# Same calls, another order: re-ordering every engine's program behind the first attention

## The chip, the cores and the metric

One Trainium2 chip, all 8 of its cores. Each core runs the same program on its own 16 of the 128 batches and talks to no other core. The metric is device time in microseconds (us) of the slowest core. The kernel before took 342.33 us, the median of three runs between 339.74 and 342.70.

## The reference

Input x is 128 batches x 32 tokens x 128 features; a condition vector of 64 features belongs to each batch. All is fp32. Eight stages with three skips around them:

```
x = x + L0_attn(L0_cond(x, cond))      # adapter with conditioned weights, then 16-head softmax attention with rotary tables
x = x + L0_ffn(L0_cond2(x, cond))      # modulated linear, then 8 experts + 1 shared, top 2 of 8
x = x + L1_attn(L1_cond(x, cond))      # modulated linear + attention over the 16 heads of one token + modulated linear,
                                       # then a recurrence over tokens whose 8x8 systems (h_kk + diag) q' = q are solved
x = x + L1_ffn(L1_cond2(x, cond))      # linear with weights generated per batch, then 8 experts, top 2 of 8
```

The experts are computed densely, all for every token: `h = silu(x W1) * (x W3)`, `y = h W2`, weighted by the router's `cw` and summed.

## The kernel before, in words

A core holds 512 tokens as four tiles of 128; behind the first attention two tiles make a chunk, so there are chunk 0 and chunk 1. Every engine (PE, DVE, ACT, POOL) has its own program, written out call by call, and runs it strictly in that order; semaphores carry the data dependences between engines. So the order in which the calls stand is the whole schedule: a call that waits holds up everything that stands behind it on its engine.

**The first attention** (lines 89 to 572) is a software pipeline of turns t = -2 ... 4. In turn t the softmax of tile t, the rotary step of tile t+1 and the output of tile t-1 (`pv`, `y`, `x1`) run together. In each turn there are named places (`mixing(t, "start")`, `"pv"`, `"y"`, `"oT"`, `"scores"`, `"x1"`, `"end"`, ...), and at such a place a function `beside(t, place)` puts calls of the later stages. On DVE the place "start" stands ahead of the transposes of the softmax of tile t-1 (L511), and "x1" stands ahead of the addition that makes x1 of tile t-1 (L566).

**The second phase** (lines 681 to 2406) has these calls for each chunk c:
- `f_...(c)`: modulated linear and router of the first feed-forward. Ahead of them stand the set-up calls `gates`, `styles`, `sums`, `demodulations` (DVE, a chain of nine small operations, L1705 to L1686), `key_demodulation` (PE and ACT in turns) and `softplus` (ACT; `softplus_in` and `softplus_out` on DVE).
- `units`: the experts. A unit is half an expert's hidden width: two matmuls up (L913, L914), silu on ACT, product on DVE (L1663), two matmuls down (L929); every second unit ACT scales (`expert_scale`) and POOL adds (L1532). Units 0 to 17 are the first feed-forward of chunk 0, 18 to 35 of chunk 1, 36 to 51 the second feed-forward of chunk 0, 52 to 67 of chunk 1. `units.to(n)` on an engine emits its part of all units below n, `units.finish(m)` all of mixture m and its last sums. The banks of the ups form a ring of three (`RING`): up of unit u waits for the product of unit u-3.
- `k_...(c)`: L1_cond. DVE and POOL share the two big products `k_products` (L1811, L1552) and `k_weighted` (L1848, L1559, L1564); `k_sums`, `k_max`, `k_mix` (L1860) are reductions on DVE; `k_oT`, `k_xo`, `k_y`, `k_y1`, `k_y2T` are a chain PE, DVE, PE, DVE, ACT.
- `m_...(c)`: the recurrence. `m_norms` to `m_beta_key` on DVE, `m_added` (L1925 on DVE, L1580 on POOL), `m_blocks` (ACT), `m_states` (PE, L1102), `m_keep_k`, `m_keep_v` (ACT); then the elimination on DVE: `m_pivot`, `m_column`, `m_products` (L1992), `m_differences` (L2006) for k = 0 to 7, with the lower rows on POOL (`m_eliminate`, L1596, L1599), the back substitution `m_back`, `m_out_of_above`, and `m_outputs` (L2039, L1606), `m_summed` (L2048), `m_gate`.
- `s_...(c)`: root mean square (`s_norm`, `s_norm_step`, `s_normalize` L2081), then a chain over PE and ACT, `s_ogT`, `s_x3T`, `s_t`, `s_z`, with `s_squares` (DVE, L2087), `s_rz` (POOL) and `s_zn` (ACT) behind it, and `s_znT`, `s_r1` on PE, `s_logits` (DVE, L2099), `s_weights` (DVE), `s_e1` (ACT, exponential). Units 36 and on need `s_znT(0)`, units 52 and on `s_znT(1)`.
- `generated_weights`: PE, ACT, a trip through DRAM by DMA, DVE (L1726, L1727).

## Time and profile before

| | |
|---|---|
| three runs | 339.74, 342.33, 342.70 us |
| profiled execution, slowest core | span 338.1 us (cores 332.8 to 338.1); no time of its own is printed beside the span |
| PE busy | 227.2 us, 67% |
| DVE busy | 227.3 us, 67% |
| ACT busy | 127.6 us, 38% |
| POOL busy | 107.4 us, 32% |
| mean granted TensorE clock of that core | 0.852 |

A row of the timeline reads: start in us from the beginning of the span, duration in us, engine, source line, operation, output <- input with their shapes, how many instructions are merged in the row, and in brackets how long the engine had been idle before and what ended that. L1252 is ACT's helper, which nearly all its calls of the second phase go through. Each fp32 matmul shows as two records.

### The profile page before, as it was taken

How to read it: one execution, taken by the hardware profiler on the slowest of the kernel's cores; microseconds unless marked ns; L12 is line 12 of the kernel's file. 1: busy time of each engine (PE TensorE's matmuls, PEld its weight loads, DVE VectorE, ACT ScalarE, POOL GpSimd, SP SyncE). 2: the span in 40 equal slices, each digit the busy share in tenths (PEclk: the TensorE clock that was granted, in tenths of full speed). 3: DMA queues.
4: the chain of work that ended last, by engine and by line, in shares of the span. 5: the costliest groups of instructions: out<-in, count | busy, mean ns of one | idle time of the engine just before them, and what ended most of it. 6: DMA issues, size and time to landing. Idle time of an engine off the chain costs nothing.

```text
span 338.1 us, 5321 instructions; the slowest of 8 cores (332.8 to 338.1 us)
## 1 busy us (share of the span) xinstructions
PE 227.2 (67%) x1491; PEld 175.6 (52%) x1491; DVE 227.3 (67%) x499; ACT 127.6 (38%) x274; POOL 107.4 (32%) x107
## 2 busy tenths in 40 slices
PE   1559879988999876865953700280823777899894
PEld 1223546666789745753823700050811655688794
DVE  0118798895854437698389799999979768813431
ACT  1101343444744843631543550033432232236643
POOL 4013331323111123190239171374123604103123
PEclk9999979999999979599895965576785559599999
DMA  7999910000000003000000000000000000000000
GB/s 178 300 333 253 319 39 2 10 1 4 2 0 2 0 1 61 0 0 2 0 2 0 2 0 0 0 1 1 3 0 0 0 1 0 4 0 2 16 1 17
DMA packets 7673, 13.15 MB, mean 39 GB/s; under 512 B 4071, under 2 KB 6413, under 8 KB 6877
## 3 DMA queue, kind: packets, MB, share of 16 engines
q1 hardware_dynamic: 7645, 12.82, 12.9%
q8 instruction: 13, 0.21, 0.2%
q14 instruction: 15, 0.12, 0.1%
HBM read 12.31 MB, written 0.51 MB: 38 GB/s over the span
## 4 chain that ended last, share of the span: by engine, by line
PE 35%; DVE 32%; issue 19%; ACT 6%; POOL 4%; DMA 1%; DVEq 1%; POOLq 0%; ACTq 0%; SPq 0%
PE ps L913 7%; PE ps L914 6%; PE ps L929 6%; PE ps L230 5%; DVE shared L1848 3%; DVE shared L1925 3%; DVE shared L1992 3%; ACT L1252 2%; DVE shared L458 2%; DVE shared L452 2%; DVE p_hid L1663 2%; DVE shared L1811 2%; DVE shared L511 1%; ACT p_sil L1252 1%; DMA shared<-start 1%
## 5 line engine op out<-in xcount | busy, mean ns | idle before, releaser
L1663 DVE TENSOR_TENSOR p_hid<-p_sil,ps 128x256 f32<-128x256 f32 x68 | 27.8, 417 | 48.8 <-ACT p_sil L1252 48.7
L1252 ACT ACTIVATE p_sil<-ps 128x256 f32<-128x256 f32 x68 | 25.4, 384 | 48.5 <-PE ps L914 46.2
L929 PE MATMUL ps<-w_w,p_hid 128*128 128x128 f32 x144 | 24.1, 294 | 11.6 <-DVE p_hid L1663 10.4
L929 PEld LDWEIGHTS ps<-w_w,p_hid 128*128 128x128 f32 x144 | 22.0, 204 | 17.6 <-issue 16.0
L1102 PE MATMUL ps<-shared,w_w 128*128 128x112 f32 x128 | 18.2, 311 | 18.8 <-DVE shared L1933 9.6
L1102 PEld LDWEIGHTS ps<-shared,w_w 128*128 128x128 f32 x128 | 17.7, 226 | 19.9 <-issue 19.9
L1532 POOL TENSOR_TENSOR p_acc<-p_acc,p_scaled 128x256 f32<-128x256 f32 x16 | 12.6, 787 | 44.0 <-ACT p_scaled L1252 43.6
L230 PE MATMUL ps<-shared 128*128 128x512 f32 x48 | 25.3, 660 | 1.0 <-ACT shared L358 0.8
L929 PE MATMUL ps<-w_w_dn,p_hid 128*128 128x128 f32 x128 | 20.9, 289 | 5.4 <-DVE p_hid L1663 5.4
L929 PEld LDWEIGHTS ps<-w_w_dn,p_hid 128*128 128x128 f32 x128 | 19.6, 201 | 9.2 <-issue 7.6
L952 PE MATMUL ps<-w_ident,shared 128*128 128x128 f32 x12 | 3.2, 361 | 30.9 <-DVE shared L1866 24.7
L914 PE MATMUL ps<-p_yT,w_w 128*128 128x256 f32 x72 | 23.9, 417 | 0.0
L913 PE MATMUL ps<-p_yT,w_w 128*128 128x256 f32 x72 | 23.8, 415 | 0.0
L1532 POOL TENSOR_TENSOR p_res<-p_res,p_scaled 128x256 f32<-128x256 f32 x16 | 11.6, 726 | 37.8 <-ACT p_scaled L1252 37.6
L1252 ACT ACTIVATE p_scaled<-ps,p_cw 128x128 f32<-128x128 f32 x68 | 21.3, 370 | 3.3 <-PE ps L929 1.1
L913 PE MATMUL ps<-p_xnT,w_w_up 128*128 128x256 f32 x64 | 21.7, 424 | 0.0
L914 PE MATMUL ps<-p_xnT,w_w_up 128*128 128x256 f32 x64 | 21.2, 417 | 0.0
L1252 ACT ACTIVATE shared<-ps 128x256 f32<-128x256 f32 (+4 forms) x26 | 12.4, 518 | 20.4 <-PE ps L952 7.0
L1252 ACT ACT_TABLE_LOAD x13 | 16.7, 1283 | 6.1 <-PE ps L914 3.3
L952 PEld LDWEIGHTS ps<-w_ident,shared 128*128 128x128 f32 x12 | 1.5, 173 | 32.8 <-issue 32.8
L1252 ACT ACTIVATE w_w<-w_w,w_in_batch 128x512 f32<-128x512 f32 x16 | 10.2, 711 | 16.2 <-DVE w_w L1939 16.2
L914 PEld LDWEIGHTS ps<-p_yT,w_w 128*128 128x128 f32 x72 | 15.0, 208 | 2.4
(241 smaller groups left out, 536.8 us busy)
## 6 DMA issues: line engine op xcount, KB each, us to landing
w_w<-w SPq DMA_DIRECT2D x1, 2304.0 KB
w_w_up<-w_up SPq DMA_DIRECT2D x1, 2048.0 KB
shared<-w_qkv SPq DMA_DIRECT2D x1, 1536.0 KB, 8.9
late<-early_rows SPq DMA_DIRECT2D x1, 1183.0 KB, 12.2
w_w<-w SPq DMA_DIRECT2D x1, 1152.0 KB
w_w_dn<-w_dn SPq DMA_DIRECT2D x1, 1024.0 KB
shared<-w_out SPq DMA_DIRECT2D x1, 512.0 KB, 10.9
shared<-start SPq DMA_DIRECT2D x1, 353.0 KB, 4.2
```

Of the source, the lines that this page charges most:

```text
L230: last = nc.tensor.matmul(bank[:, j * 512:(j + 1) * 512], xnT[:, tile, :], w_qkv[:, part * INNER + j * 512:part * INNER + (j + 1) * 512], ...
L452: nc.vector.tensor_tensor(rc[:, i, :].rearrange("p (h f) -> p h f", f=HD), psum.rearrange("p (h f) -> p h f", f=HD), cos[:].unsqueeze(1).b ...
L913: nc.tensor.matmul(bank[:, 0:CH], wa, x_in, start=True, stop=True)
L914: nc.tensor.matmul(bank[:, CH:2 * CH], wb, x_in, start=True, stop=True).then_inc(up, 1)
L929: last = nc.tensor.matmul(tile_(DOWN_BANKS[u // 2 % 2], n), tile_(hid[:, u % RING, :], n), weights, start=(which == 0 and n == 0), stop=(w ...
L1102: last = nc.tensor.matmul(STATES[n][:, h, 0:KK + D1 * D1], blocks[:, n, h].rearrange("p b n -> p (b n)"), U_[:, n, h, :], start=True, stop ...
L1252: return nc.scalar.activation(out_, in_, func, **kw)
L1532: tt(total, before, scaled[:, at % 2, :], ALU.add).then_inc(acc, 1)
L1663: tt(hid[:, u % RING, :], sil[:, u % RING, :], UP_BANK[u % RING][:, CH:2 * CH], ALU.mult).then_inc(mul, 1)
L1848: tt(prod[:, (n * H1 + lo) * D:(n * H1 + hi) * D].rearrange("p (o h d) -> p o h d", h=H1, d=D1), sf[c][:, n, lo:hi, :].unsqueeze(3).broadc ...
L1925: last = tt(added, bk4[:, i, n, :].unsqueeze(2).broadcast_to(list(added.shape)), k4[:, j, n, :].unsqueeze(1).broadcast_to(list(added.shape ...
L1992: last = tt(products, A[c][:, k, i:, :], A[c][:, i, k:k + 1, :].broadcast_to([P, width, SYS]), ALU.mult)
```

## The change

No operation is added or taken away. The lists of calls in the `beside` and `then` functions of PE, ACT, POOL and DVE are replaced by others. Names like `BEFORE["kx0"]` become plain numbers. The tile `ge` (the pairwise differences of the routers) becomes two, one per chunk, and `m_diagonal(0)` gets a wait for `lam`, as the calls that make it stand elsewhere now. The core of the diff:

```diff
 # PE
-            if (t, place) == (1, "pv"):   gates()
-            elif (t, place) == (1, "y"):  sums()
-            elif (t, place) == (2, "v"):  key_demodulation()
-            elif (t, place) == (2, "values"): f_x1T(0)
-            elif (t, place) == (3, "start"):  f_y(0)
-            elif (t, place) == (3, "v"):  f_r0(0); units.to(2)
-            ... (3, "y") units.to(4); (3, "end") 5; (4, "pv") 7; (4, "y") 10
+            if (t, place) == (0, "y"):    gates()
+            elif (t, place) == (1, "start"): sums()
+            elif (t, place) == (3, "pv"): key_demodulation()
+            elif (t, place) == (3, "y"):  f_x1T(0); f_y(0)
+            elif (t, place) == (4, "pv"): units.to(2); f_r0(0); units.to(3)
+            elif (t, place) == (4, "y"):  units.to(4)
...
+            units.to(18)
+            generated_weights()
             units.finish(0)
-            units.to(BEFORE["x2T"])          # 20
-            generated_weights()
+            units.to(20)
             k_x2T(0)
             k_kx(0)
-            units.to(BEFORE["mixed"])        # 32
+            units.to(36)
             k_oT(0)
-            units.to(BEFORE["xo"])           # 33
             k_y(0)
-            units.to(BEFORE["project"])      # 35
+            units.finish(1)
             m_project(0)
-            units.finish(1)
+            k_x2T(1)
+            k_kx(1)
             m_forgets(0, 0)
...
-            units.to(BESIDE_S["ogT"])        # 47
+            units.to(41)
             s_early(1)
+            units.to(49)
             s_ogT(1)
-            units.to(BESIDE_S["x3T"])        # 48
             s_x3T(1)
-            units.to(BESIDE_S["t"])          # 48
             s_t(1)
-            units.to(BESIDE_S["z"])          # 49
             s_z(1)
-            units.to(BESIDE_S["znT"])        # 51
+            units.to(51)
             s_znT(1)
-            units.to(END[CHUNKS])            # 52
+            units.to(53)
             s_r1(1)
             units.finish(2)
 # ACT: key_demodulation from (2, "start") to (3, "start"); softplus from behind unit 12 to (4, "oT"),
 #      where units.to(2) and f_e0(0) now stand too; k_exp(0) behind unit 25 instead of 24
             k_x2T(1)
-            m_blocks(0, 0)
             k_kxdup(1)
-            m_blocks(0, 1)
             k_scores(1)
             k_exp(1)
+            m_blocks(0, 0)
+            m_blocks(0, 1)
             m_keep_k(0, 0)
...
-            units.to(FIRST[3] + 2)           # 54
+            units.to(55)
             s_e1(1)
 # POOL: k_weighted(0) behind units.to(30) instead of to(26)
             m_own_forgets(0, 0)
-            units.finish(1)
+            k_products(1)
             m_own_forgets(0, 1)
             m_added(0, 0)
-            k_products(1)
+            k_weighted(1)
             m_added(0, 1)
             m_query(0)
-            k_weighted(1)
-            m_eliminate(0, 0, LOW - 1)
             m_own_forgets(1, 0)
...
+            m_outputs(0)
             m_query(1)
-            m_outputs(0)
 # DVE, beside the attention
-            (0, "end") squared_weights   (1, "scores") styles   (1, "end") demodulations
-            (3, "start") f_xm(0) f_yT(0)   (3, "scores") f_logits(0)   (3, "x1") f_weights(0), units up to 10 by (4, "x1")
+            (0, "start") squared_weights   (1, "start") styles, demodulations   (2, "start") softplus_in
+            (3, "x1") f_xm(0) f_yT(0)   (4, "x1") units.to(2) f_logits(0) f_weights(0) units.to(4)   (4, "end") softplus_out
 # DVE, then: units at which the k calls of chunk 0 stand, before -> after: sums 21 -> 22, max 23 -> 23, sum 25 -> 26,
 #   second k_weighted 27 -> 28, k_mix 28, 29, 30, 31 -> 29, 31, 34, 34, k_xo 32 -> 36, k_y1 33 -> 36, m_gates 35 -> 36
-            m_span(0, 0) m_key(0) k_kx0(1) m_beta_key(0) k_kx(1)
-            m_added(0, 0) m_span(0, 1) k_products(1) k_sums(1, 0) m_added(0, 1) k_sums(1, 1)
-            k_max(1) k_sub(1) k_sum(1) k_weighted(1, 0, 0) ...
+            m_span(0, 0) m_key(0) m_beta_key(0) k_products(1) k_sums(1, 0) k_sums(1, 1) k_max(1)
+            m_added(0, 0) k_sub(1) m_span(0, 1) m_added(0, 1)
+            k_sum(1) k_weighted(1, 0, 0) ...          # all k_mix(1) now ahead of m_diagonal(0)
...
             m_outputs(0)
-            for n in tiles: m_summed(0, n)
-            m_gate(0)
             m_diagonal(1)
-            s_norm(0)
             m_pivot(1, 0)
+            m_summed(0, 0)
+            m_column(1, 0)
+            m_summed(0, 1)
+            m_products(1, 0)
+            m_differences(1, 0, 0, 1)
+            m_differences(1, 0, 1, 2)
+            m_gate(0)
...                                               # s_norm_step(0) and s_normalize(0): one elimination step later
             m_out_of_above(1, 7)
+            s_logits(0)                           # was two calls later, behind m_out_of_above(1, 6)
             m_back(1, 6)
...
-            m_summed(1, 0) behind units.to(40), m_summed(1, 1) behind 41, s_norm(1) 42, s_normalize(1) 46, s_squares(1) 49
+            m_summed(1, 0) behind units.to(41), m_summed(1, 1) behind 43, s_norm(1) 45, s_normalize(1) 47, s_squares(1) 48
```

## Rows read from the trace of the kernel before

**Rows 1.** Head of the page.
```profile
span 338.1 us, 5321 instructions; the slowest of 8 cores (332.8 to 338.1 us)
```

**Rows 2.** Page, part 4: the chain that ended last, by engine.
```profile
PE 35%; DVE 32%; issue 19%; ACT 6%; POOL 4%; DMA 1%; DVEq 1%; POOLq 0%; ACTq 0%; SPq 0%
```

**Rows 3.** Stretches: from:to, length, busy us (instructions) of each engine, granted clock, DMA.
```profile
126.00:169.00 43.00, 31.40 (x158) 25.41 (x158) 29.86 (x46) 18.28 (x53) 15.82 (x11) 0.88 0.08 12
...
195.40:244.00 48.60, 15.23 (x70) 11.67 (x71) 46.92 (x109) 12.75 (x23) 19.27 (x18) 0.61 0.00 1
244.00:274.60 30.60, 13.71 (x73) 10.37 (x72) 25.68 (x74) 8.10 (x14) 12.10 (x14) 0.62 0.00 1
274.60:308.70 34.10, 30.04 (x158) 24.67 (x158) 18.84 (x62) 12.60 (x36) 7.36 (x7) 0.84 0.00 1
```

**Rows 4.** Timeline, turns 0 and 1 of the attention: queries, demodulations.
```profile
48.76 2.56 PE L230 MATMUL ps<-shared 128*128 128x512 f32 x4
...
62.05 0.20 DVE L1705 TENSOR_SCALAR p_dem<-ps 128x48 f32<-128x48 f32 x1
...
65.20 0.21 DVE L1686 SCALAR_TENSOR_TENSOR p_demod<-p_newton,p_demod 128x48 f32<-128x48 f32 x1
```

**Rows 5.** Timeline, end of the attention: x1 of tile 3.
```profile
105.30 0.29 DVE L566 TENSOR_TENSOR x<-ps,shared 128x128 f32<-128x128 f32 x1 [1.28 <-PE ps L318]
```

**Rows 6.** Timeline: two units running on PE at full pace.
```profile
329.45 0.61 PE L929 MATMUL ps<-w_w_dn,p_hid 128*128 128x128 f32 x4
...
330.76 0.61 PE L929 MATMUL ps<-w_w_dn,p_hid 128*128 128x128 f32 x4
```

**Rows 7.** Timeline: the wait behind f_e0(1), and k_x2T(0).
```profile
120.22 1.37 PE L929 MATMUL ps<-w_w,p_hid 128*128 128x128 f32 x8 [2.58 <-DVE p_hid L1663]
...
125.89 0.44 PE L952 MATMUL ps<-w_ident,p_acc 128*128 128x128 f32 x2
```

**Rows 8.** Timeline: k_weighted(0) on POOL and DVE, k_oT(0), m_norms(0), k_weighted(1, 1).
```profile
143.09 3.31 POOL L1559 TENSOR_TENSOR shared<-shared 128x1792 f32<-128x1792 f32 x1 [1.25 <-ACT shared L1252]
...
147.73 2.77 DVE L1848 TENSOR_TENSOR shared<-shared 128x1024 f32<-128x1024 f32 x1
...
158.80 0.41 PE L952 MATMUL ps<-w_ident,shared 128*128 128x128 f32 x2 [2.50 <-DVE shared L1866]
...
168.94 0.68 DVE L1891 TENSOR_REDUCE shared<-shared 128x64 f32<-128x512 f32 x1
...
206.16 0.36 DVE L1848 TENSOR_TENSOR shared<-shared 128x256 f32<-128x256 f32 x1
```

**Rows 9.** Timeline, DVE: both m_added(0), k_sum(1), m_outputs(0), m_summed(0).
```profile
176.97 5.92 DVE L1925 TENSOR_TENSOR shared<-shared 128x512 f32<-128x512 f32 x2
...
187.58 1.47 DVE L1925 TENSOR_TENSOR shared<-shared 128x512 f32<-128x512 f32 x2
...
193.96 1.07 DVE L1838 TENSOR_REDUCE shared<-shared 128x16 f32<-128x256 f32 x2 [1.55 <-ACT shared L1252]
...
244.07 1.49 DVE L2039 TENSOR_TENSOR late<-late 128x1280 f32<-128x1280 f32 x1 [0.17 <-DVE late L2033]
...
247.32 3.67 DVE L2048 TENSOR_REDUCE shared<-late 128x128 f32<-128x1024 f32 x2 [1.76 <-POOL late L1606]
```

**Rows 10.** Timeline: s_normalize(0), xnT(0), s_logits(0), product of unit 36, s_normalize(1), xnT(1).
```profile
260.52 0.41 DVE L2081 TENSOR_TENSOR shared<-shared 128x256 f32<-128x256 f32 x1
...
272.80 0.48 ACT L1252 ACTIVATE p_xnT<-ps,w_vecs 128x256 f32<-128x256 f32 x1 [0.90 <-PE ps L952]
...
274.62 0.17 DVE L2099 TENSOR_REDUCE p_m<-ps 128x2 f32<-128x16 f32 x1
...
278.30 0.42 DVE L1663 TENSOR_TENSOR p_hid<-p_sil,ps 128x256 f32<-128x256 f32 x1 [2.14 <-ACT p_sil L1252]
...
297.06 0.42 DVE L2081 TENSOR_TENSOR shared<-shared 128x256 f32<-128x256 f32 x1
...
308.29 0.47 ACT L1252 ACTIVATE p_xnT<-ps,w_vecs 128x256 f32<-128x256 f32 x1 [0.73 <-PE ps L952]
```

350 lines of the change are left out of this document (168 added, 182 removed).

## The prediction, made before the changed kernel was run

> **What bounds the kernel now.** I read the page first, then the table of stretches, then the timeline call by call. The span is 338.1 us [rows 1], 1.6 to 4.6 us under the three timed runs and 4.2 under their median; the sum below is made against the span and carried over to the median of 342.3. No single engine bounds: the last chain is PE 35%, DVE 32%, and 19% in which an engine waited for nothing visible [rows 2]. The stretches show who holds which part [rows 3]. From 126 to 169 (chunk 0's k calls beside units 20 to 35) DVE is busy 29.9 of 43.0 us and PE 31.4: neither is full, so the order of calls costs some 12 us of waits there. From 195.4 to 244 DVE is busy 46.9 of 48.6: only less DVE work, or DVE work that runs faster, helps. From 244 to 274.6 a latency chain (norm, PE, ACT) runs beside the elimination. From 274.6 to 308.7 units and chunk 1's last chain share PE. Behind 308.7 units 52 to 67 run at PE's pace, 1.31 us a unit (330.76 - 329.45) [rows 6]. So the end stands a fixed stretch behind xnT(1), 308.29 [rows 10], and what counts is when that comes.
>
> **A: attention and the rest of the first 18 units, +3.0 us.** After the change PE has emitted 4 units when the attention ends, not 10. Six units of 1.31 are 7.9 us of backlog. Against this the attention ends earlier. Step by step: in turn 1 `styles` and `demodulations` now stand ahead of DVE's transposes. DVE would be there at about 47.7, but `sums` on PE stands behind the queries, which end at 51.3 (48.76 + 2.56) [rows 4], so DVE idles some 4 us, and the chain of demodulations (65.41 - 62.05 = 3.4 us) then holds the transposes to 55.4, some 7 us later than now. This carries to about 4 us at x1 of tile 1. It is given back in turn 3: before, DVE ran f_xm and f_yT (3.5 us) ahead of the transposes of tile 2; now these come later. `key_demodulation`, now in turn 3, costs exp(3) 1.1 us. With only two units of PE work ahead of the last pv and one ahead of y, I get x1 of tile 3 done at 104.2, before 105.6 [rows 5]. From the last y on, PE has 14 ups and 16 downs, f_x1T, f_y, f_r0, the generated weights and ups 18 and 19, 23.3 us at full pace, against 16.9 before. The wait of 2.6 us behind f_e0(1) [rows 7] shrinks to about 1.7, as the generated weights fill it; softplus, two table loads among busy units, no longer holds units 13 and 14 (0.7 us). That puts k_x2T(0) at 128.4 to 129.3, before 125.89 [rows 7]: +3.0.
>
> **B: 126 to 169, -5.5 us.** Two things. First, POOL's k_weighted(0) (3.31 us and 2.9 behind it) moves behind units.to(30), and waits for the scale of unit 25. So DVE's first two k_weighted no longer run beside it: one took 2.77 beside POOL, an operand a quarter as long (L1848, 128x256) 0.36 alone [rows 8], so about 1.2 alone; two of them give 2.6 back. POOL then runs beside DVE's reductions and still has its sum about when k_mix(0, 1) asks for it. Second, units 32 to 35 no longer stand between k_oT and m_norms. From k_oT's start to m_norms is 10.1 us now (168.94 - 158.80) [rows 8]; without units between it is a chain of eight short steps of 0.25 to 0.7 us with 0.2 between them, 5.4. The four units go into PE's gaps ahead of it and cost DVE 1.4 there. Counting through with every wait I get 36.1 us for the 43.05 from k_x2T(0) to m_norms(0) (168.94 - 125.89) [rows 7, 8], so -6.9; I take -5.5, since a stall of some 3.5 us appears ahead of down 24 (ACT scales unit 23 behind the exponentials) and PE's clock may drop for a few us behind it, as it does now (0.88 in the stretch [rows 3]).
>
> **C: m_norms(0) to m_outputs(0), -2.6 us.** m_added(0, 0) takes 5.92 us beside two POOL products, the same work in m_added(0, 1) 1.47 beside none [rows 9]. After the change it stands behind k_max(1), when POOL waits for the exponentials: -4.4. Those are now asked for earlier, and span and m_added(0, 1) cover their table load: the wait of 1.55 ahead of k_sum(1) [rows 9] goes. Against this m_blocks(0) comes late on ACT (behind k_exp(1)) and m_added(0, 1) on POOL behind k_weighted(1), so the states of tile 1 land just when m_diagonal(0) asks: +0.4. generated_weights moves in here: +0.8. k_products(1) now meets POOL's product head on: +0.5. The elimination loses k_mix between its dependent steps: +0.5. The rest, a part of m_added(0, 1) and of the sum beside POOL's k_weighted(1), +1.2. DVE stays full, so this is DVE time one for one. The ends are 0 (POOL is in the way elsewhere) and -4.9 (my count without the last three). Here a rule of the notes speaks: the Trainium skill, "SBUF — State Buffer", "Who interferes with whom", has a DVE instruction with two SBUF inputs and a GpSimd instruction that reads SBUF exclude each other for a whole instruction. The two L1925 rows agree in kind; by the rule alone k_products(1) would lose up to POOL's whole product, and C would be near -1.
>
> **D: m_outputs(0) to s_logits(0), +3.8 us.** Now 30.55 (274.62 - 244.07) [rows 9, 10]. s_normalize(0) ends 16.9 us behind m_outputs(0) now. After the change products(1, 0) and all of the elimination's second step, products(1, 1) and (1, 2), stand ahead of it, and I count 20.8; the wait of 1.76 on POOL's outputs [rows 9] is filled by m_diagonal(1) and m_pivot(1, 0) to 0.7. From there to the logits the chain over PE, ACT and POOL is 13.7 us as before, and DVE, which has less elimination left, waits for it.
>
> **E: s_logits(0) to xnT(1), -3.5 us.** Now 33.7 (308.29 - 274.62) [rows 10]. The wait of 2.14 ahead of unit 36's product [rows 10] goes, as two more back substitutions stand ahead of it. More products of units stand in the wait for POOL's m_outputs(1), and I get s_normalize(1) 20 us behind the logits, now 22.9 (297.48 - 274.62) [rows 10]. Its chain to xnT(1) has no units between its matmuls: 9.3 us, now 11.3 (308.76 - 297.48). Counted -4.8; I take -3.5, since units 47 to 51 then have less PE time to hide in.
>
> **F:** s_e1(1) one unit later has PE wait 0.5 less. The move of `ge` to two tiles and the wait for `lam` cost nothing: the work they guard is over by then.
>
> **Sum:** 3.0 - 5.5 - 2.6 + 3.8 - 3.5 - 0.5 = -5.3 us, so 332.8 for the span and **337.0** for the median.
>
> **Rivals.** (1) **TensorE at its lower level in the last chain.** Between 195.4 and 274.6 PE is busy under half the time and the granted clock is 0.61, a mix of 1.2 and 2.4 GHz [rows 3]. Without units in it chunk 1's chain may run at 1.2 GHz, as chunk 0's does, which takes 12.3 us from s_normalize to xnT (273.28 - 260.93) [rows 10]: 3.0 more than my 9.3, and about 1 for the units behind it: 341.0. For it: the same chain before. Against: units up to 48 run right ahead of it.
> (2) **POOL and DVE meet elsewhere**, so C is 0: 339.6. The page on SBUF named above would have it so. For it: POOL works 19.3 us of 195.4 to 244 whatever the order [rows 3].
> (3) **Slower: the backlog of six units is never absorbed.** If PE's gaps from 126 to 169 are latency that units cannot fill, the 7.9 us less the 1.4 of x1 stay (A +6.5), and B brings only POOL's 2.6, less 1.4 of added DVE work, -1.2, as units.to(36) has PE hold k_oT back by what it is late. Sum 6.5 - 1.2 - 2.6 + 3.8 - 3.5 - 0.5 = +2.5, and +5.1 with C at 0: 344.8 to 347.4, taken as 346. It decides if unit 33's product comes more than 5 us behind k_mix's readiness. Against it: PE is idle 11.6 of 43 us there.
> That the change does nothing is no case: engines keep the order of the calls.
>
> **Chances.** Under 1% (3.4 us) a change of this kernel cannot be told from none. My forecast, 0.45, all faster. Rival 1, 0.15: 0.03 faster, 0.11 same, 0.01 slower. Rival 2, 0.15: 0.05, 0.09, 0.01. Rival 3, 0.20: 0, 0.06, 0.14. Else, 0.05: 0.02, 0.01, 0.02. Together faster 0.55, same 0.27, slower 0.18. Range: low 332, with B, C and E at their counted ends (-6.9, -4.9, -4.8, sum -10.3); high 345.5, which takes in rivals 1 and 2 and the near part of rival 3. The forecast's own range is 332 to 339.5.
>
> **What would show it.** A: x1 of tile 3 at 104 and k_x2T(0) near 129. B: m_norms(0) near 166 and no unit between k_oT(0) and m_project(0). C: m_added(0, 0) under 2.5 us, m_outputs(0) near 239. D: DVE idle some us ahead of L2087 and L2099 of chunk 0, logits near 273. E: xnT(1) near 303. The prediction is wrong if PE's product waits in 126 to 169 grow instead of shrinking, if POOL's k_weighted(0) holds k_mix(0, 1), or if s_logits(0) comes later than 277.

## The result: 325.0 us, 4.3% under the kernel before

The kernel after takes 325.02 us, median of four runs (324.72 to 325.84), the kernel before 342.51 on the same chip (lowest 339.74); the ratio is 0.9572, 95% interval [0.9538, 0.9606]. The quotient of the two medians is lower, 0.949, and the ratio is what the rest goes by; on a second chip, where the kernel before took 339 us, it was 0.9595 [0.9577, 0.9614]. The forecast was 337.0 with a range from 332: the direction was right, the size was less than half of what came. Only undisturbed executions enter the ratios; where a run with a disturbed die has to be told of, its experiment says so.

The page of after, its head and busy times:

```profile
span 323.3 us, 5320 instructions; the slowest of 8 cores (320.9 to 323.3 us)
PE 226.6 (70%) x1491; PEld 175.8 (54%) x1491; DVE 211.5 (65%) x499; ACT 125.4 (39%) x272; POOL 108.8 (34%) x107
```

Against [rows 1] the span is 14.8 us shorter. DVE issues the same 499 instructions and is busy for 15.8 us less (227.3 before); PE's busy time has not moved. The stretches of after, in the columns of [rows 3], cut at k_x2T(0), m_norms(0), m_outputs(0), the two s_logits and the end:

```profile
127.30:161.60 34.30, 28.54 (x162) 24.55 (x162) 25.75 (x43) 17.83 (x53) 17.67 (x13) 0.95 0.09 15
161.60:235.90 74.30, 36.96 (x174) 27.81 (x174) 61.39 (x142) 25.42 (x51) 32.04 (x22) 0.68 0.00 1
235.90:265.90 30.00, 9.50 (x47) 6.54 (x48) 25.09 (x70) 7.31 (x13) 12.61 (x15) 0.61 0.00 0
265.90:297.00 31.10, 29.21 (x172) 24.70 (x173) 19.65 (x67) 14.19 (x40) 8.05 (x8) 0.94 0.01 2
297.00:323.30 26.30, 21.49 (x132) 19.27 (x131) 8.31 (x26) 14.02 (x39) 7.25 (x10) 1.00 0.04 11
```

The granted clock is 0.95 in the first of them, where [rows 3] has 0.88, and 0.94 in the fourth, where it has 0.84; from 161.6 to 265.9 it is as low as before.

The slowest core of one execution is a thin base. The profile holds all eight, so the table gives the median over the cores for each stretch, in us; it is read from the starts of the DVE rows of x1 of tile 3, m_norms(0), m_outputs(0) and the two s_logits. Most of the experiments below are in it too.

| kernel | to x1(3) | to m_norms(0) | to m_outputs(0) | to s_logits(0) | to s_logits(1) | rest |
|---|---|---|---|---|---|---|
| before | 105.6 | 61.4 | 75.1 | 30.6 | 35.7 | 27.8 |
| order2 | 105.0 | 53.5 | 75.4 | 30.8 | 33.7 | 27.8 |
| order12 | 102.6 | 58.0 | 75.6 | 30.8 | 33.5 | 27.8 |
| order123 | 102.5 | 59.1 | 72.7 | 30.8 | 33.5 | 27.8 |
| end_old | 102.8 | 59.1 | 72.8 | 30.9 | 35.8 | 27.8 |
| after | 102.6 | 58.1 | 74.2 | 30.2 | 31.0 | 26.3 |
| after, second chip | 102.9 | 59.1 | 72.9 | 30.9 | 31.0 | 26.3 |
| attention_old | 105.4 | 53.7 | 72.6 | 30.9 | 31.0 | 26.3 |
| k_weighted_later | 105.2 | 60.9 | 75.1 | 30.6 | 35.8 | 27.8 |
| k_weighted_early | 102.6 | 61.4 | 72.9 | 30.9 | 31.1 | 26.3 |
| elim_not_held | 103.0 | 58.1 | 77.5 | 30.9 | 31.1 | 26.3 |
| tail_old | 102.9 | 62.9 | 75.9 | 30.3 | 31.1 | 26.3 |
| busy_k_short | 105.7 | 58.9 | 75.1 | 30.6 | 33.5 | 27.8 |
| busy_end | 105.3 | 61.4 | 75.1 | 30.6 | 34.7 | 27.7 |
| chain_short | 105.3 | 52.5 | 72.4 | 28.4 | 30.4 | 26.3 |

Two stretches take more than one value among the cores of a single execution, and this became the key: in before, the second one takes 60.7 to 61.7 us on six cores and 63.6 on cores 2 and 4, and the fifth takes 35.6 to 35.8 on seven and 33.9 on core 3. All eight run the same program. The third has two values too: in after 74.1 to 74.3 on six cores and 72.7 or 72.9 on two, on the second chip two and six, so the two rows of after differ by no more than this.

### The profile page after: what moved, and what is told of

Its sections match the earlier page's. It is cut to its first block, busy times and chain, and to the rows that moved or that the text cites. A ratio compares the mean times of both kernels' runs of the same rounds, so it can differ in the third digit from the quotient of the medians.

```text
span 323.3 us, 5320 instructions; the slowest of 8 cores (320.9 to 323.3 us)
## 1 busy us (share of the span) xinstructions
PE 226.6 (70%) x1491; PEld 175.8 (54%) x1491; DVE 211.5 (65%) x499; ACT 125.4 (39%) x272; POOL 108.8 (34%) x107
## 4 chain that ended last, share of the span: by engine, by line
PE 45%; DVE 20%; issue 17%; ACT 9%; POOL 6%; DMA 1%; DVEq 1%; ACTq 0%; POOLq 0%; SPq 0%
PE ps L929 6%; PE ps L913 6%; PE ps L914 6%; PE ps L230 6%; PE ps L318 3%; PE ps L947 2%; ACT shared L1240 2%; PE ps L1075 2%; PE ps L1102 2%; ACT L1240 1%; DVE p_hid L1646 1%; ACT late L1240 1%; POOL shared L1531 1%; PE ps L295 1%; PE ps L952 1%
## 5 line engine op out<-in xcount | busy, mean ns | idle before, releaser
L230 PE MATMUL ps<-shared 128*128 128x512 f32 x48 | 26.8, 692 | 1.0 <-ACT shared L358 0.8
L929 PE MATMUL ps<-w_w,p_hid 128*128 128x128 f32 x144 | 22.7, 284 | 5.1 <-DVE p_hid L1646 4.9
L1102 PE MATMUL ps<-shared,w_w 128*128 128x112 f32 x128 | 19.7, 327 | 8.8 <-ACT w_w L1240 6.7
L1102 PEld LDWEIGHTS ps<-shared,w_w 128*128 128x128 f32 x128 | 19.4, 242 | 11.7 <-issue 11.7
L913 PE MATMUL ps<-p_yT,w_w 128*128 128x256 f32 x72 | 21.8, 385 | 0.0
L914 PE MATMUL ps<-p_yT,w_w 128*128 128x256 f32 x72 | 21.4, 379 | 0.0
L929 PEld LDWEIGHTS ps<-w_w_dn,p_hid 128*128 128x128 f32 x128 | 18.6, 191 | 3.9 <-issue 2.6
L913 PE MATMUL ps<-p_xnT,w_w_up 128*128 128x256 f32 x64 | 20.5, 404 | 0.0
L929 PE MATMUL ps<-w_w_dn,p_hid 128*128 128x128 f32 x128 | 19.5, 277 | 1.3 <-DVE p_hid L1646 1.3
L1075 PE MATMUL ps<-shared,w_same_batch 128*128 128x512 f32 x8 | 7.5, 1035 | 17.9 <-POOL shared L1550 17.9
L914 PE MATMUL ps<-p_xnT,w_w_up 128*128 128x256 f32 x64 | 20.0, 395 | 0.0
L416 POOL TENSOR_TENSOR shared<-shared 128x384 f32<-128x384 f32 x4 | 6.6, 1652 | 31.9 <-DVE shared L458 31.9
L230 PEld LDWEIGHTS ps<-shared 128*128 128x128 f32 x48 | 9.4, 214 | 11.2 <-issue 10.9
```

Of the source, the lines that this page charges most:

```text
L230: last = nc.tensor.matmul(bank[:, j * 512:(j + 1) * 512], xnT[:, tile, :], w_qkv[:, part * INNER + j * 512:part * INNER + (j + 1) * 512], ...
L416: nc.gpsimd.tensor_tensor(rot[:, 0, POOL_ROPE], rc[:, 0, POOL_ROPE], rs[:, 0, POOL_ROPE], ALU.add).then_inc(b_pool("q"), 1)
L913: nc.tensor.matmul(bank[:, 0:CH], wa, x_in, start=True, stop=True)
L914: nc.tensor.matmul(bank[:, CH:2 * CH], wb, x_in, start=True, stop=True).then_inc(up, 1)
L929: last = nc.tensor.matmul(tile_(DOWN_BANKS[u // 2 % 2], n), tile_(hid[:, u % RING, :], n), weights, start=(which == 0 and n == 0), stop=(w ...
L1075: nc.tensor.matmul(FA_BANKS[c][n], same_batch[:], fm[:, n].rearrange("p h n -> p (h n)"), start=True, stop=True).then_inc(m_pe[c](f"fa{n}" ...
```

## The experiments

**The change in four parts.** Each kernel has the new order of all engines up to a point and the old one behind it; order2 has it in the one stretch from k_x2T(0) to m_norms(0), which DVE's `generated_weights` (0.65 and 0.17 us) leaves for the elimination.

```
order2    old attention | NEW k_x2T(0)..m_norms(0) | old elimination | old end
order12   NEW attention | NEW                      | old elimination | old end
order123  NEW attention | NEW                      | NEW ..m_outputs(0) | old end
end_old   NEW attention | NEW                      | NEW ..s_logits(0)  | old end
```

> The kernel before with the new order of all four engines in one stretch alone, from k_x2T(0) to m_norms(0); attention, elimination and the end keep the old order (DVE's generated_weights moves out of the stretch, as in the change). Theory L: the stretch takes about 35 us instead of 43, half of it by DVE products that run undisturbed, and since DVE is full behind it all of it reaches the end: 334.5. Theory W, with the prediction's -5.5 for this stretch: 337. A third reading, that the stretch only gains so much because the attention left fewer units done (so that PE has more to fill it with): the stretch gains under 4 us here, 338.5 or more.

> As order2, and the attention with the first 18 units in the new order too. The two traces put k_x2T(0) 1.45 us later under the new order. Theory L: this lateness is real and adds up, so 1.5 us above order2: 336. The third reading: the units left over fill gaps from k_x2T(0) to m_norms(0), and order12 is 1 us or more below order2. The prediction had +3.0 for this part: 337.5.

> The new order everywhere up to m_outputs(0); the old one behind it. From m_norms(0) to m_outputs(0) the two traces differ by 0.9 us only (75.13 and 74.26). Theory L: POOL's elimination of chunk 0 is held back, DVE's products of the first step take 1.4 instead of 2.3 us, but m_added(0, 1) behind k_weighted(1) gives it back in a wait of 2.8 us; so 1 us under order12: 335. The prediction had -2.6 for this part: 333.5 to 334. The remaining 10 us down to the 325.0 of the whole change would then lie behind m_outputs(0).

> The kernel after with the old order of all engines behind s_logits(0) (DVE's back substitutions 6 to 1 and units 36 to 67). In the traces s_logits(0) to s_logits(1) takes 31.1 us in after, 35.6 in order123 and 33.7 in order2, and the rest 26.3 against 27.7. Theory P: the old end costs 3.5 to 5.5 us, 0.972; what is then left between here and order123 (0.9715), the new order from m_outputs(0) to s_logits(0), is worth 0 to 1 us. The prediction had -4.0 for the end and +3.8 for the part ahead of it; by that this kernel would be slower than order123: 0.983.

Measured: order2 0.9695 [0.9673, 0.9717] (329.28 us), order12 0.9761 [0.9737, 0.9785] (331.48), order123 0.9715 [0.9680, 0.9750] (329.91), end_old 0.9725 [0.9664, 0.9785] (332.0). So one stretch alone brings 10.1 us, twice the forecast for it, the new attention costs 2.2 on top, the elimination gives about 1.6 back (the intervals overlap), and the new end 4 to 5 by the ratios (by the table 4.0 against order123 and 6.3 against end_old, whose fifth stretch is 35.8 on six cores and 33.9 on two). The part from m_outputs(0) to s_logits(0), for which +3.8 was forecast, is worth nothing: 30.8 us in order123 and 30.9 in end_old.

The table says something that the times hide. Of order2's 10 us, 7.9 lie in the stretch that was changed (61.4 to 53.5) and 2.0 in the end (35.7 to 33.7), where no call was moved.

**One call on POOL, alone.** The prediction gave POOL's k_weighted(0) 2.6 us of this stretch.

```
 before, POOL:  units.to(26) -> units.to(30)     ahead of k_weighted(0)     (k_weighted_later)
 after,  POOL:  units.to(30) -> units.to(26)     the same call, the way back (k_weighted_early)
```

> The kernel before with one call moved: POOL's k_weighted(0) waits for unit 29 instead of unit 25 (units.to(30)). Nothing on PE, ACT or DVE moves. Theory L (DVE lost its time to POOL operations that hold it off, and the new order gives it back): DVE's two k_weighted of chunk 0 that ran beside POOL's take about 1.4 us instead of 2.8, the four 128x1024 ones sum to about 8.5 us instead of 11.4, m_norms(0) comes 2 to 3 us earlier and the time falls by 2 to 3 us, to 339.5. Theory W (the gain of the whole change is waits between engines and the placing of units, the prediction's way of counting): DVE is not full in this stretch, what it saves turns into waits for units, and the time stays within 1 us of 342.3.

> The kernel after with POOL's k_weighted(0) back at unit 25 (units.to(26) ahead of it in place of units.to(30)). In the kernel before the opposite move changed nothing. Theory L2 (DVE is the tight engine between k_x2T(0) and k_normalize(0) in the new order, where PE's units no longer make it wait, so what POOL holds off counts here): DVE's two k_weighted of 128x1024 take 2.3 to 2.8 us each again instead of 1.2, the sum waits less, and the time rises by 1.5 to 2.5 us, to 0.963. Theory W (also in the new order the stretch is set by units and waits): within 0.002 of the kernel after.

Measured: k_weighted_later 0.9997 [0.9982, 1.0012]; k_weighted_early 0.9694 [0.9675, 0.9713], against 0.9595 [0.9577, 0.9614] for after on the same chip: 3.3 us slower. The groups of k_weighted_later between 120 and 175 us (line, shapes, count, then busy us, mean ns, and the idle time ahead with its releaser) show both halves:

```profile
L1848 DVE TENSOR_TENSOR shared<-shared 128x1024 f32<-128x1024 f32 x2 | 2.6, 1318 | 0.0
L1860 DVE TENSOR_REDUCE shared<-shared 128x64 f32<-128x576 f32 x2 | 2.2, 1120 | 1.7 <-POOL shared L1564 1.7
```

DVE's two products went from 2.32 and 2.77 us to 1.32, as forecast, and of those 2.4 us DVE then waits 1.7 for POOL's sum, which comes late since unit 29's scale does; the rest goes to units. In the new order unit 29 is emitted early enough, so the same to(30) makes nobody wait. A step whose price was right was worth nothing in the time without its neighbours.

In k_weighted_early the other half of the price shows. Its stretches (columns as in [rows 3]):

```profile
142.50:145.00 2.50, 0.57 (x3) 0.17 (x1) 2.40 (x2) 2.38 (x8) 2.50 (x1) 1.00 0.00 0
145.00:147.50 2.50, 0.77 (x6) 0.78 (x7) 2.50 (x4) 0.00 (x0) 2.36 (x2) 1.00 0.00 0
147.50:150.00 2.50, 2.50 (x10) 2.21 (x9) 2.50 (x3) 0.38 (x1) 2.36 (x3) 0.55 0.00 0
```

DVE is held by POOL (3.27 us for the first of its products), so it gives PE no unit products, PE is busy 1.3 of 5 us, and then it works at 0.55 of its clock when the products do come. So the 3.3 us hold some of the clock too; how much was not separated.

**TensorE's clock, by matmuls that nobody reads.** That made the clock a suspect, and the kernel before shows it. Its core 4 first, then the same windows on its core 3:

```profile
137.50:140.00 2.50, 2.50 (x10) 2.14 (x9) 1.64 (x5) 0.08 (x1) 0.00 (x0) 0.50 0.00 0
160.00:162.50 2.50, 2.50 (x9) 2.19 (x8) 0.44 (x2) 0.90 (x3) 0.58 (x1) 0.50 0.00 0
290.00:294.00 4.00, 3.44 (x12) 3.11 (x13) 3.04 (x11) 1.87 (x7) 0.72 (x1) 0.50 0.01 2
```

```profile
137.50:140.00 2.50, 2.50 (x17) 2.24 (x16) 0.74 (x3) 2.47 (x4) 1.10 (x2) 1.00 0.00 0
160.00:162.50 2.50, 2.50 (x21) 2.40 (x20) 1.23 (x5) 1.68 (x5) 0.00 (x0) 1.00 0.00 0
290.00:294.00 4.00, 4.00 (x24) 3.05 (x23) 2.70 (x8) 1.83 (x7) 1.43 (x2) 1.00 0.01 2
```

From 137.5 to 140 PE is full on both, with 10 matmuls on core 4 (0.50, its level of 1.2 GHz) and 17 on core 3 (1.00, 2.4 GHz). Core 4 spans 338.1 us and core 3 332.8. The other two windows hold different calls on the two cores, as core 3 is some 3.4 us ahead by then; lined up by the calls, its clock falls there as well, behind k_oT(0) for about as long, and from 285 to 289 for less long. The same matmul of a unit behind k_oT(0), core 4 and then core 3, at 1.06 us where it takes 0.59 at the high level:

```profile
159.61 1.06 PE L914 MATMUL ps<-p_yT,w_w 128*128 128x256 f32 x2
```

```profile
156.48 1.06 PE L914 MATMUL ps<-p_yT,w_w 128*128 128x256 f32 x2
```

So three places can lose the clock. From x1 of tile 3 to k_normalize(0) core 3 takes 49.7 us, five cores 50.1 to 50.8, and cores 2 and 4, at 0.50 behind unit 21, 52.6; from there to m_norms(0) all eight take 10.9 to 11.0. Ahead of each fall stand waits of PE: on core 4 1.95 and 1.01 us between 132 and 137, 2.50 ahead of k_oT(0) [rows 8], 2.21 at 288. They are not enough by themselves: core 3 has 1.95 and 1.20 us ahead of the same units and keeps 1.00 there. The experiments fill these waits in the kernel before and move nothing:

```
+ FILL = {20: 4, 21: 2, 26: 2, 27: 3, 28: 1, 29: 1}     (busy_k_short; 5 more ahead of k_oT(0))
+ def fill(count, x):                                   (in busy_k 8, 4, 5, 6, 3, 4 and 11)
+     for _ in range(count):
+         nc.tensor.matmul(ps[:, 5, CH:2 * CH], ident[:], x, start=True, stop=True, ...)
  def unit_down(u):
+     fill(FILL.get(u, 0), ...)                         (busy_end: {39: 3, 40: 9, 41: 3})
      pe.wait_ge(mul, u + 1)
```

> The kernel before, all calls in place, and 41 matmuls of 128x256 more on PE whose results nobody reads: 8, 4, 5, 6, 3 and 4 of them ahead of the downs of units 20, 21, 26, 27, 28 and 29 and 11 ahead of k_oT(0), where PE waits now (1.95, 1.01, 1.16, 1.33, 0.71, 0.83 and 2.50 us; one such matmul takes 0.215 us at full clock). In before, PE works at half its clock from 136.97 to 142.2 and from 158.8 to 162.2, each time right behind such waits. Theory K (a good part of what the change won between k_x2T(0) and m_norms(0) is that PE no longer idles and keeps its clock): the granted clock stays at 1.00 from 137 to 142 and from 159 to 162, m_norms(0) comes 2 to 4 us earlier, time 0.990. Theory L (POOL's hold on DVE alone): PE waits for DVE there, so a faster PE waits longer, 1.000, or up to 1.004 if the added matmuls are in the way.

> The kernel before with 15 such matmuls in the end stretch: 3, 9 and 3 ahead of the downs of units 39, 40 and 41, where PE waits 0.82, 2.21 and 0.85 us. In before, PE works at half its clock from 290.6 to 295.8, and with the new end it does not in that stretch. Theory K: the clock stays at 1.00 there, six matmul groups of about 1.06 us take 0.6, the units behind follow at PE's pace, and the end comes 1.5 to 2.6 us earlier, 0.994. Theory W (the new end gains by the order of units against DVE's and ACT's steps alone): 1.000.

> busy_k with fewer of the added matmuls: 4, 2, 2, 3, 1 and 1 ahead of the downs of units 20, 21, 26, 27, 28 and 29 and 5 ahead of k_oT(0). One of them took 0.43 us in busy_k and not 0.215 (it counts as two in the trace), so that there 11 of them held k_oT(0) back by 4.4 us, yet m_norms(0) came only 2.7 later than in before, with the clock at 1.00 from 125 to 170. Theory K: without that delay the full clock shows: m_norms(0) 1.3 to 2 us earlier than in before, almost all of it behind k_oT(0), since DVE's own work sets the pace ahead of it; 0.995. Theory L: within 0.001 of 1.000, and the 10 us of order2 in this stretch owe nothing to the clock.

Measured: busy_k 1.0085 [1.0067, 1.0103], slower. I had read the merged rows wrongly: a 128x256 matmul counts as two there and takes 0.43 us, so the fillers were twice as long as the waits. With 18 of the 41, busy_k_short, it is 0.9895 [0.9845, 0.9945], faster than before but with a wide interval. busy_end 0.9957 [0.9941, 0.9972], with 1.7 us too much ahead of unit 40's down. busy_k_short's rows at the same places:

```profile
137.50:140.00 2.50, 2.50 (x17) 2.32 (x16) 1.18 (x4) 2.20 (x5) 0.72 (x1) 1.00 0.00 0
160.00:162.50 2.50, 2.50 (x21) 2.42 (x20) 1.23 (x5) 1.58 (x6) 0.45 (x1) 1.00 0.00 0
```

Now all eight cores take 58.9 to 59.0 us from x1 to m_norms(0), where before they took 60.7 to 63.6: 2.5 us on the median core, 4.7 on cores 2 and 4. That is the clock, shown alone: PE does more work there and the stretch is shorter. The expectation of 1.3 to 2 us, almost all of it behind k_oT(0), was a little low but right in the place: from k_normalize(0) to m_norms(0) it is 9.2 us on all cores instead of 10.9 to 11.0, 1.8 less. Up to k_normalize(0) it is 49.7 on all, what core 3 had without fillers, and 2.9 less than on cores 2 and 4, so there PE at half the clock sets the pace and DVE only at the full one. The end stretch, untouched by these fillers, took 33.5 on all cores instead of 35.7: it came 2.5 us earlier, and over its eight microseconds around unit 40 the clock was 0.75 and 0.82 where before it was 0.88 and 0.50. In all the kernels with the old end a core's fifth stretch is 33.4 to 33.9 us where its mean clock is 0.89 or more and 35.6 or more where it is 0.84 or 0.85 (busy_end aside, with its fillers in the way); order2's end, with 0.92 to 0.93 and 33.6 to 33.8, is of the first kind.

For after's slowest core the same check reads 1.00 at 137.5 to 140 and through all of 272 to 300, and one low spot is left in the k stretch, on this core and two others; five cores have 1.00 all through it:

```profile
137.50:140.00 2.50, 2.50 (x17) 2.14 (x16) 1.90 (x6) 2.08 (x5) 1.01 (x1) 1.00 0.00 0
157.50:160.00 2.50, 2.50 (x14) 2.48 (x13) 0.28 (x2) 1.88 (x6) 1.16 (x2) 0.50 0.00 0
284.00:288.00 4.00, 2.69 (x18) 2.17 (x17) 2.02 (x8) 1.67 (x5) 0.00 (x0) 1.00 0.00 2
```

**POOL and DVE, in the new order.**

```
products_behind_unit  DVE:   + units.to(21)  ahead of k_products(0)
elim_not_held         POOL:  m_eliminate(0, 0, 5), m_own_forgets(1, 0)          (swapped)
elim_3_first          POOL:  m_eliminate(0, 0, 3), m_own_forgets(1, 0), m_eliminate(0, 3, 5)
```

> The kernel after, unchanged, on the chip of the next three runs, so that they can be compared with it: 0.957 of the time of before.

> The kernel after with DVE's product of unit 20 put ahead of k_products(0) again, as before. In the kernel after DVE starts k_products(0) 40 ns ahead of POOL's and takes 1.36 us, POOL's 3.75; here POOL's starts first. Theory L2: DVE's takes 3.1 us, k_sums(0, 0) comes 1.8 us plus a wait of up to 1 us later, and the time rises by 2 us, to 0.963. Theory W: POOL's own product ends 1.2 us earlier and k_sums(0, 1) no longer waits for it (0.61 now), units fill the rest: within 0.002 of the kernel after.

> The kernel after with POOL's m_own_forgets(1, 0) behind m_eliminate(0, 0, 5), so that POOL's part of chunk 0's elimination starts with the first column, about 9 us earlier, beside DVE's products of the first steps. Theory L2: the five operations of products(0, 0) take 2.26 us in place of 1.43 and the steps behind them lose a little each, +1 to +1.5 us at m_outputs(0), 0.961. Theory W: POOL's columns come earlier, own_forgets(1, 0) was early anyway, nothing waits: the same or 0.5 us faster, 0.956.

> The kernel after with POOL's m_own_forgets(1, 0) behind three columns of POOL's elimination instead of ahead of all (elim_not_held had it behind five and cost 3.9 us). In elim_not_held the stretch from m_diagonal(0) to m_norms(1) took 1.6 us more (13.9 against 12.3) with POOL's products beside DVE's, and m_span(1, 0) then waited 4.80 us for the late own_forgets. Here own_forgets(1, 0) comes as early as its input lets it. Theory L: only the hold of POOL on DVE is left, but it is now paid early instead of late: 0.959 to 0.962. If the hold is worth the whole 3.9 us: 0.970. If it was the late own_forgets alone: 0.955 to 0.959.

Measured: products_behind_unit 0.9614 [0.9571, 0.9658], elim_not_held 0.9711 [0.9685, 0.9737], elim_3_first 0.9579 [0.9564, 0.9594], again (after, unchanged) 0.9595 [0.9577, 0.9614]. So which of the two starts k_products(0) first is worth nothing measurable in the time, as theory W had it. In the stretch it is worth more than the medians show (59.5 against 59.1): products_behind_unit keeps the clock at 1.00 on all cores, and after's cores with 1.00 have 58.0, so it costs 1.5 there, and the next stretch gives most of that back (72.7 instead of 74.2, a shorter wait ahead of m_diagonal(0)). In after DVE starts 40 ns ahead:

```profile
130.89 1.36 DVE L1794 TENSOR_TENSOR shared<-shared 128x1152 f32<-128x1152 f32 x1 [0.61 <-ACT shared L1240]
130.93 3.75 POOL L1531 TENSOR_TENSOR shared<-shared 128x1152 f32<-128x1152 f32 x1 [3.73 <-ACT shared L1240]
```

1.36 and 3.75 us, where before the two took 3.14 (DVE) and 2.57 (POOL): the loser's loss, 1.8 or 1.2 us, changes sides. By the Trainium skill, "SBUF — State Buffer", "Who interferes with whom", the one that starts first has the shared ports for its whole instruction; the rows agree.

elim_not_held costs 3.9 us, but not by that. Its rows:

```profile
216.44 1.05 POOL L1550 TENSOR_TENSOR shared<-shared,w_own_later 128x512 f32<-128x512 f32 x1
219.89 1.22 DVE L1922 TENSOR_TENSOR_SCAN w_w<-ps,w_own_heads 128x512 f32<-128x512 f32 x1 [4.80 <-PE ps L1075]
```

POOL's own_forgets(1, 0), at 208.87 on after's profiled core, comes at 216.44, since it now stands behind a column of the elimination that waits for DVE, and then DVE waits 4.80 for what follows from it: two in-order queues that hold each other up in turn. elim_3_first takes the late own_forgets away and keeps POOL's early products, and is as fast as after. What POOL takes from DVE there is the same early or late.

**Two swaps that should have helped.**

```
 POOL: m_added(0, 0); - k_weighted(1); m_added(0, 1); + k_weighted(1)
 POOL: + m_own_forgets(1, 1); m_eliminate(0, 5, 6); - m_own_forgets(1, 1)
```

> The kernel after with two swaps on POOL: m_added(0, 1) ahead of k_weighted(1), and m_own_forgets(1, 1) ahead of m_eliminate(0, 5, 6). In the trace of after DVE waits 2.79 us ahead of m_diagonal(0) for states(0, 1), which wait for POOL's m_added(0, 1), and 2.25 us ahead of m_span(1, 1) for POOL's own_forgets(1, 1); POOL is idle from 176.8 to 180.6 and from 218.0 to 219.9. Theory P: both waits go, less 1.0 to 1.5 us that m_added(0, 1) now holds off DVE's m_added(0, 0): -3.5 us, 0.949. Rival (what POOL gives up in one place it holds off in another): -1 us or less, 0.957 or more.

Measured: 0.9553 [0.9474, 0.9632], 326.31 us, not told from after. The stretch is 73.2, between after's 72.9 and 74.2. Its rows:

```profile
177.37 3.03 POOL L1559 TENSOR_TENSOR shared<-shared 128x1024 f32<-128x1024 f32 x1
178.16 2.69 DVE L1908 TENSOR_TENSOR shared<-shared 128x256 f32<-128x256 f32 x1
197.53 0.62 DVE L1936 TENSOR_TENSOR late<-late,p_lam 128x256 f32<-128x256 f32 x1
```

The wait ahead of m_diagonal(0), 2.79 us on after's profiled core, is gone, and m_added(0, 0) on DVE takes 3.9 us in place of 1.75 (the L1908 row is the longer of its two operations), beside the product that POOL now does in its former idle time. The rival was right: an idle POOL is not free when DVE is full.

**Units between the small calls.**

```
 PE:  - units.to(36)                    + units.to(32)
        k_oT(0)                           k_oT(0)
                                        + units.to(33)
        k_y(0)                            k_y(0)
      - units.finish(1)                 + units.to(35)
        m_project(0)                      m_project(0); + units.finish(1)       (ACT and DVE alike)
```

> The kernel after (0.9595 of before on the chip of the last runs, 0.957 on the first), with units 32 to 35 back between k_oT(0), k_y(0) and m_project(0) on PE, ACT and DVE. If the chain from k_normalize(0) to m_norms(0) is bound by its round trips (10.97 us with units between, 7.16 without), it grows by 3.5 to 4 us here, and the head of the stretch loses four products, 1.4 us, so m_norms(0) comes 2 to 2.5 us later: 0.9665. The prediction had -4.7 + 1.4 = -3.3 for this step. If the units in the gaps ahead cost PE more than that, +1 us: 0.9625.

Measured: 337.41 us, 0.9898 [0.9824, 0.9972], 12 us above after, where 2 to 2.5 were expected. Two things add up. On the six cores 2 to 7 the span is 325.3 to 330.3, so the order itself costs some 6.5: 3.8 to m_norms(0) and 1.7 to 3 in the elimination (how much of the 3.8 is clock was not separated; the clock alone was worth 1.8 at this place in busy_k_short). PE runs out of units at 149 while DVE still mixes, and comes back at half its clock:

```profile
148.37 0.61 PE L929 MATMUL ps<-w_w,p_hid 128*128 128x128 f32 x4
155.05 0.66 PE L952 MATMUL ps<-w_ident,shared 128*128 128x128 f32 x2 [6.07 <-DVE shared L1853]
155.50 1.06 PE L913 MATMUL ps<-p_yT,w_w 128*128 128x256 f32 x2
```

The other 6 us are on cores 0 and 1 alone, where PE was granted neither of its two levels from 278 to 326 (core 1):

```profile
294.00:298.00 4.00, 3.03 (x30) 2.48 (x29) 0.19 (x1) 1.60 (x6) 0.00 (x0) 0.81 0.00 0
```

Each of this kernel's four runs had two or four such cores, in pairs (0 and 1 in all, 4 and 5, 6 and 7), at 334 to 336 us, while the others took 325 to 331; after's runs had none. Why this order brings it on is open. The Trainium skill, "TensorE: Matmul & The Clock Gate", "Seeing it yourself", describes a peak-current limit that takes a whole die to 13/16 of the clock. 0.81 is that number, but here two cores of the die show it and the other two have 1.00, so whether it is this limit is open too.

**The old attention with the new rest, and a filled chain.** attention_old has the old order up to k_x2T(0). chain_filled and chain_short are attention_old with fillers on PE around chunk 0's last chain, which runs at half the clock in both kernels.

```
 PE:  + pe.wait_ge(*m_dve[0].done("ss2")); fill(8)       (chain_filled: 6, 4, 6 and 2 at four steps)
      + pe.wait_ge(*m_dve[0].done("uo1")); fill(1)
        s_ogT(0); s_x3T(0); s_t(0); s_z(0)               (chain_filled: 2 ahead of s_x3T(0))
      + fill(4)                                          (chain_filled: 6)
        s_znT(0); s_r1(0)                                (chain_filled: 2 ahead of s_r1(0))
```

> The kernel after with the old order in the attention and in the first 18 units. With the stretches behind m_norms(0) old, the new attention cost 2.2 us (0.9761 against 0.9695). Theory P (the stages add up): 2.2 us faster than the kernel after, 0.953. Rival: the new attention leaves more units for the gaps behind k_x2T(0) and pays back there, or in the end stretch: no difference, 0.9595. The prediction had +3.0 for the attention: 0.951.

> attention_old (323.3, 0.947 to 0.953 of before) with 28 such matmuls on PE around chunk 0's last chain: 6 behind the sum of squares of s_norm(0), 4, 6 and 2 behind three of its root steps, so that PE is busy when s_ogT(0) comes, and 2, 6 and 2 between its own matmuls. PE's clock is at half there from 238.9 to 269.7. Theory K: it is at 1.00 from s_ogT(0) on, the chain of 12.2 us from s_ogT(0) to s_logits(0) gets 1.5 to 2.5 us shorter, and the first units behind it run at full pace, 1.5 us more: 320, 0.941. Rival: the chain is bound by ACT and DVE steps, and the added matmuls stand ahead of its own by up to 0.4 us each: 0.950.

> attention_old with 13 added matmuls: 8 behind the sum of squares of s_norm(0), 1 behind its last root step, 4 between s_z(0) and s_znT(0). In chain_filled the 18 ahead of s_ogT(0) ended 3.5 us behind s_normalize(0), and the chain from s_ogT(0) to s_logits(0) then took 9.2 us with the clock at 1.00 instead of 12.2 with it at half, so that nothing was won in sum (0.9522, attention_old 0.9474 with an interval of 0.9411 to 0.9538). Theory K: s_ogT(0) comes right behind s_normalize(0), s_logits(0) 2.5 to 3 us earlier, and the end 2 to 3 us earlier than in attention_old: 320.5, 0.944. Rival: the added matmuls end late again or the clock has not risen by then: 323, 0.952.

Measured: attention_old 323.3 us, 0.9474 [0.9411, 0.9538], its cores 318.0 to 322.6 against 321.5 to 324.1 of after on the second chip. The parts add up: the old attention is worth 2 to 3 us under either rest (the two ratios, 0.9474 and 0.9595, would make it 4, but the first has a wide interval), so the new rest behind the old attention is the better order of the two. chain_filled 323.29, 0.9522 [0.9500, 0.9544]: its fillers ended 3.5 us late. chain_short took 318.64 and 319.63 us in two of five executions and 335.9 to 337.1 in three, in which cores 4 to 7 were granted 0.77 to 0.79 and took 330 to 336 while cores 0 to 3 took 313 to 319; so it has no single time, and its two good executions say what the clock is worth and not that this kernel is better. attention_old's rows of the chain, then chain_short's:

```profile
253.04 0.66 PE L952 MATMUL ps<-w_ident,shared 128*128 128x128 f32 x2 [11.99 <-DVE shared L2081]
254.43 1.19 PE L1128 MATMUL ps<-shared,w_wo 128*128 128x256 f32 x2 [0.73 <-ACT shared L1249]
264.13 0.99 PE L1157 MATMUL ps<-w_w_r,p_xnT 128*128 128x8 f32 x4 [0.71 <-ACT p_xnT L1249]
```

```profile
251.28 0.41 PE L959 MATMUL ps<-w_ident,shared 128*128 128x128 f32 x2
252.42 0.67 PE L1135 MATMUL ps<-shared,w_wo 128*128 128x256 f32 x2 [0.73 <-ACT shared L1261]
260.19 0.58 PE L1164 MATMUL ps<-w_w_r,p_xnT 128*128 128x8 f32 x4 [0.72 <-ACT p_xnT L1261]
```

From s_ogT(0) to s_r1(0) it is 11.09 us at half the clock and 8.91 at the full one, and the stretch from m_outputs(0) to s_logits(0) is 28.4 on all eight cores, where seven had 30.9.

## Why the prediction was wrong, step by step

**The account.** By the table's medians the sum of the stretches falls from 336.2 to 322.4, 13.8 us. In the old order the low clock costs 2.5 in the second stretch and 2.2 in the fifth, as busy_k_short shows: 4.7. What is left of the second stretch, 58.9 to order2's 53.5, is 5.4. The new attention costs 2.1 (order12 against order2, both stretches). The elimination gives 0.9 to 2.9, the fifth stretch 2.5 (33.5 to 31.0), the rest 1.5. The split of clock and order is read in the old order; that both add up exactly in the new one was not tried.

**A, +3.0: the step held, 0.9 too dear.** The stall ahead of the demodulations is there (DVE idle 3.93 us at turn 1), x1 of tile 3 comes at 102.5 where 104.2 was forecast, and the backlog of units costs 4.5 us behind it (53.5 to 58.0). Together +2.1; at k_x2T(0) itself, 127.34 after 125.89, +1.45 were to be seen. Among cores at full clock in both kernels (52.5 in order2, 58.0 in order12) it is 3.1, so the forecast's price was right for the order, and part of it came back as clock.

**B, -5.5: the step failed by a term that was not in it.** On the median core the old order has 61.4 and order2 53.5, -7.9. The prediction saw the clock of 0.88 [rows 3] and carried it over ("may drop for a few us behind it, as it does now"); it never asked what the low clock cost nor what would become of it when the waits ahead of it went. At a clock of 1.00 all through the stretch, busy_k_short has 58.9 on its eight cores and order2 52.5 on three of its own: the order is worth 6.4 (up to 0.8 of it DVE's generated_weights, which left the stretch), close to the -6.9 that was counted before it was shaded to -5.5. The low clock costs 2.5 in before and still 1.0 in order2, on the medians, which makes the other 1.5. Inside, two sub-terms were off. POOL's k_weighted(0) was taken as 2.6 us by itself, and is 0 alone and 3.3 with the rest of the order. The tail was taken as -4.7; from k_normalize(0) to m_norms(0) the old order has 11.0, at full clock 9.2, and order2 at full clock 6.2, so 3.0 is order and 1.8 was clock, which the prediction put down to the units between. Before's profiled core is its core 4, so the fall from 43.05 to after's 34.27 there, -8.8, holds 2.2 us that the median core of before did not lose.

**C, -2.6: the step failed, and the size that came near it is luck.** The stretch goes from 75.1 to 74.2 or to 72.7, by core, -0.9 or -2.4. But DVE was to stay full, "so this is DVE time one for one", and it did not. Its busy time in the stretch fell by 8.9 us, before and then after (columns as in [rows 3]):

```profile
168.94:244.07 75.13, 29.38 (x155) 23.01 (x156) 70.24 (x141) 25.55 (x52) 32.68 (x25) 0.68 0.00 1
```

```profile
161.60:235.86 74.26, 36.96 (x174) 27.81 (x174) 61.35 (x141) 25.38 (x51) 32.04 (x22) 0.68 0.00 1
```

m_added(0, 0) fell under 2.5 us as forecast (1.75), products of the elimination's first steps fell too (2.26 to 1.43), and nearly all of it went into waits. DVE's waits of more than 0.4 us inside the stretch are two in before, 2.0 us together, and seven on this core of after, 9.4 us. The two longest:

```profile
197.73 0.64 DVE L1936 TENSOR_TENSOR late<-late,p_lam 128x256 f32<-128x256 f32 x1 [2.79 <-ACT late L1240]
226.74 1.22 DVE L1922 TENSOR_TENSOR_SCAN w_w<-ps,w_own_heads 128x512 f32<-128x512 f32 x1 [2.25 <-PE ps L1075]
```

The first had 0.4 in the sum. It is 1.2 on the cores that take 72.7, which makes the difference. k_products(1) was to lose 0.5 to POOL's product, and by the rule on the shared ports that the prediction cited up to the whole of it, with C near -1. It gained, 2.34 to 1.36 us, since DVE started first:

```profile
183.86 2.34 DVE L1811 TENSOR_TENSOR shared<-shared 128x1152 f32<-128x1152 f32 x1
```

```profile
169.69 1.36 DVE L1794 TENSOR_TENSOR shared<-shared 128x1152 f32<-128x1152 f32 x1 [1.16 <-ACT shared L1240]
169.73 3.74 POOL L1531 TENSOR_TENSOR shared<-shared 128x1152 f32<-128x1152 f32 x1 [8.20 <-ACT shared L1240]
```

That the profiled pair of spans has -0.9 is therefore no support for the -1. What sets the pace of this stretch once DVE waits in it was not traced.

**D, +3.8: wrong by its whole size.** s_normalize(0) ends 18.6 us behind m_outputs(0) and not 20.8, as the products of chunk 1's first steps cost 1.42 us and not 2.26 without POOL beside them. And the chain behind it was taken over as 13.7 us, though two waits in it had nothing to do with the chain. In before s_rz(0) stood behind POOL's elimination and DVE came late to the squares; in after:

```profile
261.04 0.42 DVE L2072 TENSOR_REDUCE p_ms<-shared 128x2 f32<-128x256 f32 x1 [1.93 <-ACT shared L1240]
261.88 0.70 POOL L1591 TENSOR_TENSOR p_rz<-p_ms,p_half 128x2 f32<-128x2 f32 x1 [1.25 <-DVE p_ms L2077]
```

Both engines now wait for the chain, not it for them. From s_ogT(0) to s_r1(0) that is 11.09 us (attention_old, above) instead of 12.35, both at half the clock. On after's profiled core the clock rose in mid-chain and it is 10.23, so that there the whole takes 11.5 and not 13.7; on the cores where it did not rise, the stretch is 30.9. A chain's length was read off the old order as if it were a property of the chain.

**E, -3.5, and F, -0.5: right in kind, too small.** -4.6 and -1.5 on the profiled cores when cut at s_logits(1); cut at xnT(1), which comes at 294.50, as the prediction cut them, -5.1 and -0.9. By the table 2.2 of the 4.7 in the fifth stretch are the clock: rival 1 had it falling in the new order and it is the old order that has it low, 0.50 from 290 to 294. What F has beyond the forecast is not traced further.

On the profiled cores -14.8 us came and not -5.3. The errors of B (3.3), D (4.3), E (1.1) and F (1.0) all lie on one side and make up these 9.5, while A's and C's cancel; 2.2 of B's are that before's core 4 was the profiled one; rivals 1 to 3 all pointed the other way, and so the range had no room at its lower end.
